# Causal attention with split-precision probabilities: a third buffer for the split probabilities, LayerNorm in smaller pieces, and the whole rounding on ScalarE

**Profiler page.** The page is one execution under the profiler, slowest core; times in us unless marked ns, Lnnn a source line. Parts: engine busy times, 40 slices in busy tenths (PEclk is TensorE's granted clock), DMA queues, the critical chain, the costliest instruction groups (busy, mean ns, idle before and its releaser), DMA issues.

```text
span 1611.0 us, 40503 instructions
## 1 busy us (share of the span) xinstructions
PE 1371.5 (85%) x15520; PEld 1042.4 (65%) x15520; DVE 1127.3 (70%) x2252; ACT 1062.3 (66%) x2301; POOL 1210.2 (75%) x1224
## 2 busy tenths in 40 slices
PE   3898888989898889866988998977968999899787
PEld 2566666666666656655777777765757777777565
DVE  2677676767676776756777878864658888778556
ACT  2677676767676767644656767665746777667577
POOL 2476878787878786866879888865768888888567
PEclk7999999999999999987889999997979999999899
DMA  6577676868676768671453444431014555544401
GB/s 166 92 138 132 113 130 119 132 119 142 118 132 116 132 119 139 110 126 27 71 103 71 73 77 80 79 77 26 5 27 71 77 78 80 78 69 78 73 14 53
DMA packets 502139, 147.57 MB, mean 92 GB/s; under 512 B 481554, under 2 KB 493372, under 8 KB 501948
## 3 DMA queue, kind: packets, MB, share of 16 engines
q1 hardware_dynamic: 498858, 144.20, 51.0%
q10 hardware_dynamic: 3090, 0.78, 0.2%
HBM read 8.40 MB, written 2.10 MB: 7 GB/s over the span
## 4 chain that ended last, share of the span: by engine, by line
POOL 21%; PE 17%; issue 6%; DMA 4%; ACT 4%; DVE 3%; SPq 0%; POOLq 0%; ACTq 0%; DVEq 0%
POOL lparts L546 5%; POOL work L564 5%; DMA lpt<-lparts 4%; POOL work L582 3%; PE quad L1540 3%; PE bank L310 2%; POOL work L552 2%; PE bank L312 2%; PE bank L311 2%; POOL big L621 1%; PE bank L1560 1%; PE wide L1517 1%; DVE mid L1009 1%; PE bank L1588 1%; PE quad L310 1%
## 5 line engine op out<-in xcount | busy, mean ns | idle before, releaser
L488 POOL TENSOR_TENSOR parts<-prob,parts 128x1280 f16<-128x1280 f32 x128 | 336.6, 2630 | 36.8 <-ACT parts L685 29.8
L709 ACT ACTIVATE prob<-quad,negmax 128x128 f32<-128x128 f32 (+3 forms) x512 | 239.6, 529 | 77.6 <-DVE negmax L1015 40.9
L1015 DVE TENSOR_REDUCE negmax<-quad 128x2 f32<-128x256 f32 (+3 forms) x256 | 210.4, 822 | 104.5 <-PE quad L1424 103.9
L685 ACT ACTIVATE mid<-bank 128x512 fp32r<-128x512 f32 x192 | 115.4, 601 | 165.0 <-PE bank L312 83.7
L1421 PE MATMUL quad<-mid 64*128 64x128 f32 (+3 forms) x1536 | 192.9, 357 | 10.1 <-ACT prob L709 10.0
L1540 PEld LDWEIGHTS quad<-big 64*128 64x128 f32 x3072 | 178.7, 190 | 27.6 <-issue 27.6
L1540 PE MATMUL quad<-big 64*128 64x128 f32 x3072 | 187.8, 276 | 0.0
L310 PE MATMUL wide<-va_hi,pt 128*128 128x65 f16 x1280 | 136.0, 197 | 57.0 <-DMA pt<-parts 56.2
L310 PEld LDWEIGHTS wide<-va_hi,pt 128*128 128x128 f16 x1280 | 118.8, 99 | 95.7 <-DMA pt<-parts 76.9
L481 POOL CAST parts<-prob 128x512 f16<-128x512 f32 x128 | 78.4, 612 | 124.0 <-DMA pt<-parts 112.2
L546 POOL TENSOR_TENSOR lparts<-lprob,lparts 128x512 f16<-128x512 f32 x128 | 148.8, 1163 | 26.2 <-ACT lparts L685 26.2
(11 more groups left out here) (212 smaller groups left out, 3818.7 us busy)
## 6 DMA issues: line engine op xcount, KB each, us to landing
vsh<-lva SPq DMA_DIRECT2D x112, 130.0 KB, 2.5
pt<-parts SPq DMA_TRANSPOSE x128, 5.2
lpt<-lparts SPq DMA_TRANSPOSE x128, 3.1
out<-xf SPq DMA_DIRECT2D x8, 256.0 KB, 2.3
stage<-in_L_ffn_wqkv SPq DMA_DIRECT2D x2, 768.0 KB
hs<-xf SPq DMA_DIRECT2D x10, 127.0 KB
hs<-xf ACTq DMA_DIRECT2D x6, 127.0 KB
stage<-in_L_ffn_w SPq DMA_DIRECT2D x2, 341.0 KB
```

What stands on the lines that cost most here:

```text
L488: pool.tensor_tensor(parts[g % 2][:, SCORES:], prob[g % 4][:, :], parts[g % 2][:, 0:SCORES], ALU.subtract).then_inc(p_lo, 1)
L685: return act.activation(dst, src, ACT.Copy)
L709: ex = act.activation(prob[(2 * q + e) % 4][:, SO[j]:SO[j] + SW[j]], bank[2 * (n % 2) + e][:, 0:SW[j]], ACT.Exp, bias=negmax[:, q % 2, j, ...
L1015: dve.tensor_reduce(negmax[:, q % 2, j, :], two[:, :, 0:SW[j]], AX.X, ALU.max, negate=True).then_inc(s_max, 1)
```

**Starting point.**

| what | value |
|---|---|
| median of 3 runs | 1615.88 us (1614.36 to 1619.78) |
| the profiled execution, its span | 1612.76 us, 1611.0 us |
| busy share of the span: TensorE, GpSimd, VectorE, ScalarE | 85%, 75%, 70%, 66% |
| one subtraction for a low part (GpSimd, 128x1280), 128 of them | 2630 ns |
| one high part's last 512 columns (GpSimd), 128 of them | 612 ns |
| first and last transpose of `parts`, start | 54.9 us, 714.2 us |

**Computes.**

```python
x = x + _layernorm(_L0_attn_ref(_layernorm(x, axis=-1), w_q, w_k, w_v, w_o), axis=-1)
x = x + _layernorm(_L0_ffn_ref(_layernorm(x, axis=-1), ...), axis=-1)

def _L0_attn_ref(x, w_q, w_k, w_v, w_o):      # x is (8, 512, 128), 16 heads
    q = jnp.einsum('ntc,hdc->nhtd', x, w_q)
    k = jnp.einsum('ntc,hdc->nhtd', x, w_k)
    v = jnp.einsum('ntc,hdc->nhtd', x, w_v)
    a = jnp.einsum('nhtd,nhsd->nhts', q, k) / jnp.sqrt(jnp.asarray(dk, x.dtype))
    a = jnp.where(mask[None, None], -jnp.inf, a)          # causal
    a = jax.nn.softmax(a, axis=-1)
    y = jnp.einsum('nhts,nhsd->nthd', a, v)
    return y.reshape(y.shape[0], y.shape[1], -1) @ w_o
```

**Patch.**

- `parts` has three buffers instead of two: head g waits for the transpose of head g - 3, not of g - 2.
- ScalarE rounds all 1280 columns of a head; GpSimd's rounding of 512 columns is gone.
- GpSimd no longer does a LayerNorm in one run after a subtraction, but in pieces spread over slots 1 to 7 of a sequence, at most about half a norm after the two subtractions of a slot. VectorE's statistics move to slots 0, 2 and 4.
- To make room, `xn` goes and `bk` moves into the end of `stage`, where it is normalised in place.

```diff
-            parts = [sa(f"parts{n}", [P, 2 * SCORES], F16) for n in range(2)]
+            parts = [sa(f"parts{n}", [P, 2 * SCORES], F16) for n in range(3)]
...
-                sp.dma_start_transpose(pt[g % 3][:, :, :], parts[g % 2][:, :]).then_inc(p_turned[g % 3], 16)
+                sp.dma_start_transpose(pt[g % 3][:, :, :], parts[g % 3][:, :]).then_inc(p_turned[g % 3], 16)
...
-            def a_high(g):
-
-                pool.wait_ge(s_exp, NT * (g // 2 + 1))
-                if g >= 2:
-                    pool.wait_ge(p_turned[(g - 2) % 3], 16 * ((g - 2) // 3 + 1))
-                pool.tensor_copy(parts[g % 2][:, HIGH:SCORES], prob[g % 4][:, HIGH:]).then_inc(p_rest, 1)
...
             def a_low(g):
                 pool.wait_ge(p_hi, g + 1)
-                pool.wait_ge(p_rest, g + 1)
-                if g >= 2:
-                    pool.wait_ge(p_turned[(g - 2) % 3], 16 * ((g - 2) // 3 + 1))
-                pool.tensor_tensor(parts[g % 2][:, SCORES:], prob[g % 4][:, :], parts[g % 2][:, 0:SCORES],
+                if g >= 3:
+                    pool.wait_ge(p_turned[g % 3], 16 * (g // 3))
+                pool.tensor_tensor(parts[g % 3][:, SCORES:], prob[g % 4][:, :], parts[g % 3][:, 0:SCORES],
                                    ALU.subtract).then_inc(p_lo, 1)
...
             for p in ASLOTS:
                 for q in pair_at(p, -1):
                     a_low(2 * q)
-                    a_high(2 * q + 1)
                     a_low(2 * q + 1)
...
-                if s == 4 and 1 <= b < BATCH:
-                    a_root(e_step, 4 * NT * b, mv, vare, rstd, e_rstd, 2 * b)
-                    a_normed(lambda j: x1[:, NT * (b - 1) + j, :], lambda j: xf[:, NT * (b - 1) + j, :], mv, rstd, e_norm)
...
-                for q in pair_at(p, 0):
-                    a_high(2 * q)
...
+                if 2 <= b <= BATCH and s == 1:
+                    out_root(b - 2)
+                if 2 <= b <= BATCH and s == 2:
+                    out_norm(b - 2, (0, 1))
+                if 2 <= b <= BATCH and s == 3:
+                    out_norm(b - 2, (2, 3))
+                if 0 <= b < BATCH - 2 and s == 3:
+                    first_root(b + 2)
+                if 0 <= b < BATCH - 2 and s == 4:
+                    first_norm(b + 2, (0, 1))
+                if 1 <= b < BATCH and s == 5:
+                    back_root(b - 1)
+                    back_norm(b - 1, (0, 1))
+                if 1 <= b < BATCH and s == 6:
+                    back_norm(b - 1, (2, 3))
+                if 1 <= b < BATCH and s == 7:
+                    add_back(b - 1)
+                if 0 <= b < BATCH - 2 and s == 7:
+                    first_norm(b + 2, (2, 3))
...
             def a_high(g):
-                if g >= 2:
-                    act.wait_ge(p_turned[(g - 2) % 3], 16 * ((g - 2) // 3 + 1))
+                if g >= 3:
+                    act.wait_ge(p_turned[g % 3], 16 * (g // 3))
                 act.wait_ge(s_exp, NT * (g // 2 + 1))
-                copy(parts[g % 2][:, 0:HIGH], prob[g % 4][:, 0:HIGH]).then_inc(p_hi, 1)
+                copy(parts[g % 3][:, 0:SCORES], prob[g % 4][:, :]).then_inc(p_hi, 1)
...
-                if s == PAIRS - 1 and b + 2 < BATCH:
...
+                if s == 2 and 0 <= b < BATCH - 2:
                     n_at = a_stats(n_step, n_at, a_tile(x1, b + 2), stats0)
                     n_at = a_aggregate(n_step, n_at, stats0, mv0)
```

More of the change, by code:

```diff
@@ L52 @@
 SCORES = sum(SW)
-HIGH = SCORES - 512
 HEADS_A = BATCH * H
@@ L173, in sandwich @@
         stage = sb("stage", [P, 4096])
+        bk = stage[:, 4096 - T:].rearrange("p (j c) -> p j c", j=NT)
         cols_raw = sb("cols_raw", [P, 9])
@@ L206, in sandwich @@
             xta = [xt, xt2]
-            xn = sa("xn", [P, NT, C])
-            bk = sa("bk", [P, NT, C])
             yt = [sa(f"yt_{s}", [P, T], F32R) for s in ("hi", "lo")]
@@ L266, in sandwich @@
         s_ps, s_max, s_exp = sem("scores_ps"), sem("scores_max"), sem("probs_ready")
-        p_hi, p_rest, p_lo = sem("probs_hi"), sem("probs_rest"), sem("probs_lo")
+        p_hi, p_lo = sem("probs_hi"), sem("probs_lo")
         p_turned = [sem(f"probs_turned{n}") for n in range(3)]
@@ L463, in a_root, with a_low, first_norm, back_norm @@
                 pool.wait_ge(root, 2 * n)
[L465 to L470, removed]
+            def a_low(g):
+                pool.wait_ge(p_hi, g + 1)
+                if g >= 3:
+                    pool.wait_ge(p_turned[g % 3], 16 * (g // 3))
+                pool.tensor_tensor(parts[g % 3][:, SCORES:], prob[g % 4][:, :], parts[g % 3][:, 0:SCORES],
+                                   ALU.subtract).then_inc(p_lo, 1)
+            def first_norm(b, js):
+                for j in js:
+                    pool.tensor_scalar(xh[:, j, :], x1[:, NT * b + j, :], mv0[:, j, 0:1], rstd0[:, j:j + 1],
+                                       ALU.subtract, ALU.mult).then_inc(xh_ready, 1)
+            def back_norm(b, js):
+                for j in js:
+                    pool.tensor_scalar(bk[:, j, :], bk[:, j, :], mv[:, j, 0:1], rstd[:, j:j + 1],
+                                       ALU.subtract, ALU.mult).then_inc(e_norm, 1)
+            def add_back(b):
+                here = slice(NT * b, NT * b + NT)
+                pool.wait_ge(e_norm, 9 * b + 4)
+                pool.tensor_tensor(x1[:, here, :], x1[:, here, :], bk[:, :, :], ALU.add).then_inc(e_norm, 1)
+            def out_norm(b, js):
+                for j in js:
+                    pool.tensor_scalar(xf[:, NT * b + j, :], x1[:, NT * b + j, :], mv[:, j, 0:1], rstd[:, j:j + 1],
+                                       ALU.subtract, ALU.mult).then_inc(e_norm, 1)
+            def first_root(b):
                 a_root(n_step, 2 * NT * (b + 1), mv0, vare0, rstd0, n_rstd, b + 1)
@@ L473, in a_first_norm, with back_root, out_root @@
                     pool.wait_ge(t_ps, TURN[("x", b - 1)] + 1)
-                a_normed(lambda j: x1[:, NT * b + j, :], lambda j: xh[:, j, :], mv0, rstd0, xh_ready)
-            def a_high(g):
-                pool.wait_ge(s_exp, NT * (g // 2 + 1))
-                if g >= 2:
-                    pool.wait_ge(p_turned[(g - 2) % 3], 16 * ((g - 2) // 3 + 1))
-                pool.tensor_copy(parts[g % 2][:, HIGH:SCORES], prob[g % 4][:, HIGH:]).then_inc(p_rest, 1)
-            def a_low(g):
-                pool.wait_ge(p_hi, g + 1)
-                pool.wait_ge(p_rest, g + 1)
-                if g >= 2:
-                    pool.wait_ge(p_turned[(g - 2) % 3], 16 * ((g - 2) // 3 + 1))
-                pool.tensor_tensor(parts[g % 2][:, SCORES:], prob[g % 4][:, :], parts[g % 2][:, 0:SCORES],
-                                   ALU.subtract).then_inc(p_lo, 1)
-            a_first_norm(0)
+            def back_root(b):
+                a_root(e_step, 4 * NT * b + 2 * NT, mv, vare, rstd, e_rstd, 2 * b + 1)
+            def out_root(b):
+                a_root(e_step, 4 * NT * b + 4 * NT, mv, vare, rstd, e_rstd, 2 * b + 2)
+            first_root(0)
+            first_norm(0, range(NT))
             for p in ASLOTS:
@@ L494, in _ @@
                     a_low(2 * q)
-                    a_high(2 * q + 1)
                     a_low(2 * q + 1)
+                if p == -1:
+                    first_root(1)
+                    first_norm(1, range(NT))
                 b, s = divmod(p, PAIRS)
-                if s == 4 and 1 <= b < BATCH:
-                    a_root(e_step, 4 * NT * b, mv, vare, rstd, e_rstd, 2 * b)
-                    a_normed(lambda j: x1[:, NT * (b - 1) + j, :], lambda j: xf[:, NT * (b - 1) + j, :], mv, rstd, e_norm)
@@ L501, in _ @@
-                b, s = divmod(p, PAIRS)
-                if s == PAIRS - 1 and b + 2 < BATCH:
-                    a_first_norm(b + 2)
-                for q in pair_at(p, 0):
-                    a_high(2 * q)
[L506 to L512, removed]
+                if 2 <= b <= BATCH and s == 1:
+                    out_root(b - 2)
@@ L514, in a_last_norm @@
+                if 1 <= b < BATCH and s == 6:
[4 more added lines that the diff above has]
+                    first_norm(b + 2, (2, 3))
             def a_last_norm(step):
-                b = BATCH
+                b = BATCH - 1
                 if step == 0:
-                    a_root(e_step, 4 * NT * b - 2 * NT, mv, vare, rstd, e_rstd, 2 * b - 1)
+                    back_root(b)
@@ L519, in a_last_norm @@
                 elif step in (1, 2):
-                    for j in (2 * step - 2, 2 * step - 1):
-                        pool.tensor_scalar(xn[:, j, :], bk[:, j, :], mv[:, j, 0:1], rstd[:, j:j + 1],
-                                           ALU.subtract, ALU.mult).then_inc(e_norm, 1)
+                    back_norm(b, (2 * step - 2, 2 * step - 1))
                 elif step == 3:
-                    here = slice(NT * (b - 1), NT * b)
-                    pool.wait_ge(e_norm, 9 * b - 5)
-                    pool.tensor_tensor(x1[:, here, :], x1[:, here, :], xn[:, :, :], ALU.add).then_inc(e_norm, 1)
```

(19 more changed lines are left out.)

**Effect.** Change in run time: -3.8%.

The kernel takes 1555.58 us (1553.52 to 1556.61) where it took 1615.14 us on the same chip: a ratio of 0.9624, 95% interval 0.9603 to 0.9645, or about 60 us less. The forecast was 1580 us with 1560 to 1612 us; the direction was right, the gain was larger than the whole range allowed.

The account below looks back on a forecast made before the run. The prediction took TensorE, the busiest engine in the global attention, as held up most by late transposed probabilities. 46 us gained less 10 us given back made 36 us: 1616 - 36, about 1580 us, range 1560 to 1612 us.

Parts of the forecast that it names:

- 46 us of TensorE's idle time taken away: Global attention: if TensorE's whole wait for transposed probabilities goes, the stage gains 7% of 659 us, 46 us.
- 10 us given back for ScalarE's longer copies: Global attention: exponentials stand behind ScalarE's longer copies and scores behind exponentials, costing 10 us of the 46 us.
- TensorE's speed: Global attention: a granted clock of 0.97 was noted, but no gain from faster matmuls entered the sum.
- the reuse of two buffers: Global attention: `parts` refills wait for the transpose of two heads earlier, making transposes late; part of the 22.4 us wait.
- GpSimd's norms in front of a subtraction: Global attention: LayerNorms run in one burst ahead of a subtraction, making transposes late; part of the 22.4 us wait.
- the third buffer's effect on the refill: Global attention: with a third `parts` buffer the refill waits for a transpose about one head older; not sized separately.
- The way to the other side: Global attention: ScalarE's waits persist on top of 8.2 us, a pair takes 10.7 us, kernel about 1635 us; slower: chance 0.10.

**Why the prediction was wrong.**

**The main cause.** The 60 us came from two parts that add. Cutting GpSimd's LayerNorms into pieces, alone with two buffers, took 2.2% off (1577.50 us, about 35 us); a third buffer for the split probabilities alone took 1.5% off (1588.31 us, about 23 us); the two together, without the move of the rounding, 3.7% (1552.95 us). The whole change took 3.8% off (1555.58 us).

**The steps that failed.** The prediction's sum was 46 us of TensorE's idle time taken away, less 10 us given back for ScalarE's longer copies: 36 us. Two of its terms failed: TensorE's speed, which it put at nothing and which brought about 15 us, and the 10 us given back, which did not show. Beside the sum, it put the third buffer first among the causes of the idle time and priced neither cause by itself.

**The two causes, unweighted.** The prediction read TensorE's wait for the transposed probabilities, 22.4 us in 320 us, named two causes for it, first the reuse of two buffers and then GpSimd's norms in front of a subtraction, and let the whole wait go. With the third buffer alone that wait was still 23.6 us, with single waits of up to 3.2 us; over the whole execution it was 56.2 us before, 45.4 us with the buffer alone, 30.3 us with the pieces alone and 22.4 us with the whole change. The long waits come from GpSimd's order: between the second subtraction of a slot and the next high part (the probabilities rounded by ScalarE, which the next subtraction needs) there are about 2.9 us (260.8 to 263.7 us in the kernel whose norms were made whole again); a norm of 5.9 us there starts the next subtraction 3.0 us late, its transpose lands late, and TensorE stands for 2.5 us. In the kernel before, the same norm starts a subtraction 3.5 us late, and TensorE stands for 3.26 us. The row of total waits names the transpose; only the timeline shows that it was GpSimd's run in front of the subtraction that had made it late. The buffer brought its gain in part by another way, for which the prediction had no term: TensorE's wait for the exponentials in front of new scores fell from 10.0 to 1.1 us with the buffer alone, and was 10.9 us with the pieces alone.

The Trainium skill, in Perfetto Trace Analysis, section Optimizing Scalar/DVE Operations, says that where ScalarE or VectorE isn't saturated but causes bubbles on other engines, breaking up instructions may let work be completed sooner. Here a run of instructions was broken up, not the instructions, and on GpSimd, and this case's runs point the same way: GpSimd was busy 75% of the span of the kernel before, and cutting the runs, with every instruction as long as before, takes the time from 0.9923 to 0.9624 of the kernel before (1599.26 to 1555.58 us).

**The term that was left out: TensorE's speed.** The prediction noted the granted clock of 0.97 and counted idle time only. It forecast 46 us from that, and idle time gave about that: TensorE's busy share of a stretch of 320 us in the attention went from 89.3 to 95.5%, which is 6.5% of 659 us or 43 us. That the two are so near is in part luck: the wait for the transposes fell there by 14.7 of its 22.4 us and not whole, while TensorE's idle time fell by 19.9 us in all, so other waits gave the rest. But a matmul also became 2.4% shorter in busy time (86.0 to 84.0 ns) as the granted clock went to 1.00, another 15 us, an estimate from the same share of 659 us. The buffer alone does not bring this: with it the clock in that stretch stayed at 0.97, with the pieces alone it was 1.00. With the pieces, two buffers and the whole rounding on ScalarE it was 0.98, so the pieces do not bring all of it in every kernel. A stretch around a long wait of the kernel with whole norms shows what is at stake: behind 2.5 us of idling the granted clock stood at 0.50, the lower of the two levels (1.2 of 2.4 GHz), for 5.5 us of work. The Trainium skill, in TensorE: Matmul & The Clock Gate, section What's actually happening, says that the throttled state is the default and activity releases it; this trace agrees: 1.00 before the wait, 0.50 after it, and 1.00 again once TensorE had worked on.

**The term that was too large: what ScalarE gives back.** The prediction took 10 us off for the longer copies. The copy was sized well (1.275 us, estimated 1.33 us), but ScalarE had room: with three buffers and the norms in pieces, sharing the rounding with GpSimd or not gave 0.9633 and 0.9624 of the time before, the same within their intervals. The move costs only where two buffers are kept: 1594.99 us against 1577.50 us. There the copy waits for the transpose of two heads earlier and its extra 0.43 us comes on top, but the granted clock was also lower, 0.98 against 1.00 in 320 us of the attention; how the loss comes about stays open. So the move of the rounding is no part of the gain.

**What was right.** The stage, TensorE as its busiest engine, the direction, the norms in front of a subtraction as one of the causes, and the third buffer's effect on the refill: ScalarE's wait for old transposes went from 45.7 us to 0.3 us. The way to the other side, a pair bound by ScalarE at 10.7 us, did not come: a pair takes 9.5 us (604.6 us over 127 heads, times two) and ScalarE is busy 7.9 us of it (266.10 of 320 us).

The sum as it should have been, in us: idle time 43, speed 15, given back 0, together 58, near the 54.7 us that the stage lost in the trace.

**What to carry to other kernels.**

A helper engine that is idle a quarter of the time can still end the waits of the busiest one: what counts is the longest run that it puts in front of a step that others wait for, against the room there, not its busy share. So look at the timeline in front of the longest single wait before booking a total to the buffer that the wait is named after, and cut the side work to pieces that fit the room: here 2.9 us where a norm of 5.9 us cost a late subtraction, and about 4.5 us in another slot, where a whole norm cost nothing. Where the granted clock of the stretch is below 1.00, look for slow work behind the waits as well: here taking the waits away gave about 15 us more than the idle time in the rows.

**What the runs showed of the hardware.**

I had not expected waits of a few microseconds, in a stage where TensorE was busy about nine tenths of the time, to stand in front of half the clock. In the kernel before, a wait of 3.26 us that ended at 342 us was followed by 2 us at a granted clock of 0.50 and 2 us at 0.73, as the wait of 2.48 us was by 0.50 for 5.5 us of work in the kernel with whole norms. At 0.50 the products of 65 columns started about 0.054 us apart (342 us), at 1.00 about 0.03 us apart (304 us, both in the kernel before).

In the kernel with whole norms the busy share in the 320 us from 240 to 560 us was 91.9% (294.08 us), hardly below the 92.6% (296.42 us) of the kernel with pieces and two buffers and the rounding shared; yet it did 3379 matmuls there and the other 3532, at a granted clock of 0.96 and 1.00. Two kernels with nearly the same busy share can thus differ by 4.5% in work done, of which the busy share makes 0.8%.

The length of the longest wait does not settle it. TensorE's longest single wait for a transpose, between 60 and 640 us, was 3.2 us in the first of these two and 1.6 us in the second. But in the kernel with pieces, two buffers and the whole rounding on ScalarE the granted clock fell to 0.50 five times in that stretch, each time behind a wait of TensorE of only 1.4 to 1.7 us, four of them for the exponentials; and waits of 1.55 and 1.61 us in the same kernel, which ended at 82.5 and 109.1 us, were followed by 1.00. What decides between them is not shown here.
